# Eighteen unread matmuls per turn placed at four waits of TensorE around chain 1's cross scores

**Trace summary.** The page is one execution under the profiler, slowest core; times in us unless marked ns, Lnnn a source line. Parts: engine busy times, 40 slices in busy tenths (PEclk is TensorE's granted clock), DMA queues, the critical chain, the costliest instruction groups (busy, mean ns, idle before and its releaser), DMA issues.

```text
span 1639.5 us, 44802 instructions
## 1 busy us (share of the span) xinstructions
PE 1504.6 (92%) x17376; PEld 1349.8 (82%) x17376; DVE 1120.5 (68%) x2598; ACT 1100.7 (67%) x4968; POOL 667.6 (41%) x647
## 2 busy tenths in 40 slices
PE   6899998899988999899997999989998999989996
PEld 5689887799877998789976998869987899868995
DVE  5665667766676667776677666776677666776665
ACT  3656667577765777667776677657776577666774
POOL 1432235433453334543344344443345334453344
PEclk9899999999998999999999999999999999999999
DMA  7224342034311333223311333213332143212320
GB/s 257 97 73 148 115 157 89 24 110 129 117 57 56 121 97 101 66 68 127 119 64 53 117 118 99 83 43 102 117 117 66 46 130 105 78 53 79 117 65 14
DMA packets 54851, 155.49 MB, mean 95 GB/s; under 512 B 6384, under 2 KB 15216, under 8 KB 54640
## 3 DMA queue, kind: packets, MB, share of 16 engines
q1 hardware_dynamic: 54640, 152.63, 29.1%
HBM read 132.68 MB, written 19.92 MB: 93 GB/s over the span
## 4 chain that ended last, share of the span: by engine, by line
PE 74%; ACT 11%; DVE 10%; issue 3%; POOL 2%; SPq 0%; DMA 0%; POOLq 0%; ACTq 0%; DVEq 0%
PE ps_proj L909 24%; PE ps_proj L915 11%; PE ps_score L1065 9%; PE ps_turn L1075 9%; PE ps_proj L924 6%; ACT probs L723 6%; PE ps_out L1092 6%; DVE probs_t L890 4%; PE ps_proj L929 3%; PE ps_score L1055 3%; DVE neg_max L878 2%; ACT node_t L677 2%; PE ps_score L1075 1%; PE ps_proj L939 1%; POOL probs L642 1%
## 5 line engine op out<-in xcount | busy, mean ns | idle before, releaser
L723 ACT ACTIVATE probs<-ps_score,neg_max 128x128 f32<-128x128 f32 x2048 | 727.8, 391 | 252.5 <-DVE neg_max L878 250.8
L642 POOL TENSOR_TENSOR probs<-probs,inv_sum 128x512 f32<-128x512 f32 x512 | 532.4, 1044 | 891.3 <-DVE inv_sum L883 890.4
L723 ACT ACTIVATION_READ_ACCUMULATOR probs<-ps_score,neg_max 128x1 f32 x2048 | 472.8, 231 | 0.0
L878 DVE TENSOR_REDUCE neg_max<-ps_score 128x4 f32<-128x512 f32 x512 | 335.6, 679 | 90.3 <-PE ps_score L1065 89.8
L890 DVE COPY probs_t<-ps_turn 128x512 f32<-128x512 f32 x384 | 262.4, 683 | 131.8 <-PE ps_turn L1075 130.8
L1075 PE MATMUL ps_turn<-ident,probs 128*128 128x128 f32 x1536 | 244.7, 283 | 37.5 <-DVE probs_t L890 29.0
L909 PE MATMUL ps_proj<-node_t,w_in 128*128 128x256 f32 x1536 | 229.0, 291 | 12.4 <-ACT node_t L677 4.0
L1075 PEld LDWEIGHTS ps_turn<-ident,probs 128*128 128x128 f32 x1536 | 173.8, 143 | 68.0 <-POOL probs L642 47.1
L909 PEld LDWEIGHTS ps_proj<-node_t,w_in 128*128 128x128 f32 x1536 | 195.4, 189 | 32.0 <-issue 12.9
L1065 PEld LDWEIGHTS ps_score<-k_t,qh_t 32*128 32x128 f32 x4096 | 134.2, 196 | 32.4 <-issue 31.3
L1065 PE MATMUL ps_score<-k_t,qh_t 32*128 32x128 f32 x4096 | 159.0, 294 | 1.1 <-ACT qh_t L677 1.0
(11 more groups left out here) (109 smaller groups left out, 2113.5 us busy)
## 6 DMA issues: line engine op xcount, KB each, us to landing
w_in<-w_in_dram SPq DMA_DIRECT2D x126, 512.0 KB, 3.6
w_out<-w_out_dram SPq DMA_DIRECT2D x84, 512.0 KB, 3.8
w_in_dram<-w_in SPq DMA_DIRECT2D x18, 512.0 KB, 3.5
w_out_dram<-w_out SPq DMA_DIRECT2D x12, 512.0 KB, 4.7
ctx_t<-ctx_t_dram SPq DMA_DIRECT2D x16, 256.0 KB, 4.0
x_in<-x_dram SPq DMA_DIRECT2D x16, 256.0 KB, 2.8
out_dram<-result SPq DMA_DIRECT2D x16, 256.0 KB, 2.1
probs_t<-we_t_dram SPq DMA_DIRECT2D x14, 256.0 KB, 3.7
```

The costliest lines, as they stand in the source:

```text
L642: nc.gpsimd.tensor_tensor(p, p, bcast(inv_sum[:, u % 4, :], G, SEQ), ALU.mult).then_inc(signal["scaled"], 1)
L723: last = nc.scalar.activation(probs[:, u % PROBS, i, :], ps_score[j][:, i * SEQ:(i + 1) * SEQ], ACT.Exp, bias=neg_max[:, u % 4, i:i + 1], ...
L878: nc.vector.tensor_reduce(neg_max[:, u % 4, :], ps_score[j][:].rearrange("p (i k) -> p i k", i=G), AX_X, ALU.max, negate=True).then_inc(si ...
```

**Timings so far.**

| What | Value |
|---|---|
| median time of three executions | 1637.99 us (1637.5 to 1639.51) |
| profiled execution: own time, span | 1641.41 us, 1639.5 us |
| mean granted TensorE clock, as a share of full speed | 0.979 |
| TensorE matmuls busy | 1504.6 us, 92% |
| VectorE, ScalarE, GpSimd busy | 1120.5, 1100.7, 667.6 us |
| chain that ended last: TensorE, ScalarE, VectorE | 74%, 11%, 10% |
| TensorE (L1075, ps_score) waiting for GpSimd's scaling | 30.6 us in 24 waits, longest 2.7 |
| TensorE (L1075, ps_turn) waiting for VectorE's copies | 29.0 us in 41 waits, longest 0.9 |

**Reference program.**

```python
x = x + tanh(g_xattn[0]) * xattn(layernorm(x), ctx, ctx)      # cross attention, banded softmax
# gated node chain
for c in range(6):
    q = ew[c, 0] * (nodes[in_q] @ We[eq] + be[eq])
    k = ew[c, 1] * (nodes[in_k] @ We[ek] + be[ek])
    v = ew[c, 2] * (nodes[in_v] @ We[ev] + be[ev])
    nodes[c] = act_w[c] * mha(q, k, v, Wq[c], Wk[c], Wv[c], Wo[c]) + q
x = x + tanh(g_ffn[0]) * layernorm(nodes[5], ln_g, ln_b)
```

**Modification.** A new step kind `fill` is added to TensorE's list. `F10/10` stands for ten matmuls in stage 0 of chain 1. Each multiplies the identity by the 128x512 band mask into `ps_out`, the bank of the mix, at a time when nobody needs its contents: no step reads them, and the next mix overwrites them. The wait in the step is for `R/00`, which was already needed by steps before it. 18 matmuls are added per turn, 144 in all. The other edits keep the weight preparation at its places in the list.

```diff
 ORDERS = {
     "pe": """
-        S0/10 cross_out/01 T0/10 T1/10 S1/10 turn/01 T2/10 k/01 T3/10 qh/01 T4/10 T5/10 T6/10 T7/10 S0/01 M/10
+        S0/10 cross_out/01 F10/10 T0/10 T1/10 F2/10 S1/10 turn/01 T2/10 k/01 T3/10 qh/01 T4/10 T5/10 F3/10 T6/10
+        F3/10 T7/10 S0/01 M/10 cross_out/11 v/01 T0/01 ...
...
+    kind = name.rstrip("0123456789")
+    part = int(name[len(kind):] or 0)
...
+    counted = [n for n, st in enumerate(steps) if st.kind != "fill"] + [len(steps)]
     out, n = [], 0
-    for part, place in zip(parts, at):
+    for part, place in zip(parts, (counted[place] for place in at)):
...
+                elif st.kind == "fill":
+                    had = Step("mix", 1 - z, st.stage, 0, st.job)
+                    need(*at("out_taken", had._replace(kind="out_rest")))
+                    for n in range(st.part):
+                        nc.tensor.matmul(ps_out[:], ident_r[:], band_r[:].rearrange("p h k -> p (h k)"),
+                                         start=True, stop=True)
```

More of the change, by code:

```diff
@@ L57 @@
 STAGES = 1 + NODES
-NAMES = {"S": "scores", "X": "soft", "D": "scale", "T": "turn_p", "M": "mix", "R": "out_rest"}
+NAMES = {"S": "scores", "X": "soft", "D": "scale", "T": "turn_p", "M": "mix", "R": "out_rest",
+         "F": "fill"}
 ORDERS = {
     "pe": """
-        S0/10 cross_out/01 T0/10 T1/10 S1/10 turn/01 T2/10 k/01 T3/10 qh/01 T4/10 T5/10 T6/10 T7/10 S0/01 M/10
[L69 to L78, removed]
@@ new lines @@
+        S0/10 cross_out/01 F10/10 T0/10 T1/10 F2/10 S1/10 turn/01 T2/10 k/01 T3/10 qh/01 T4/10 T5/10 F3/10 T6/10
+        F3/10 T7/10 S0/01 M/10 cross_out/11 v/01 T0/01 k/02 T1/01 turn/11 T2/01 k/11 T3/01 qh/11 M/01 S0/11 v/11
+        edge/02 node_out/02 k/03 T0/11 T1/11 qh/02 k/12 T2/11 S0/02 T3/11 v/02 M/11 edge/12 T0/02 node_out/12 T1/02
+        k/04 qh/12 v/00 T2/02 S0/12 T3/02 v/12 M/02 edge/03 node_out/03 T0/12 T1/12 qh/03 v/13 T2/12 S0/03 T3/12
+        k/13 M/12 edge/13 node_out/13 T0/03 T1/03 qh/13 v/03 T2/03 S0/13 T3/03 v/14 M/03 edge/04 T0/13 node_out/04
@@ new lines @@
+        T1/13 k/14 qh/04 T2/13 v/04 S0/04 T3/13 k/05 M/13 edge/14 node_out/14 T0/04 T1/04 qh/14 k/06 T2/04 S0/14
+        T3/04 v/15 M/04 edge/05 node_out/05 T0/14 T1/14 qh/05 v/05 T2/14 S0/05 T3/14 k/15 M/14 edge/15 node_out/15
+        T0/05 T1/05 qh/15 v/06 T2/05 S0/15 T3/05 k/16 M/05 edge/06 node_out/06 T0/15 T1/15 qh/06 T2/15 S0/06 T3/15
+        edge/16 M/15 T0/06 node_out/16 T1/06 qh/16 T2/06 turn/00 S0/16 T3/06 keys/00 M/06 edge/07 last_out/07 T0/16
+        T1/16 turn_back/07 q/00 T2/16 S0/00 v/16 keys/10 T3/16 T0/00 turn/10 T1/00 M/16 S1/00 T2/00 edge/17 v/10
@@ L79 @@
+        T3/00 T4/00 last_out/17 T5/00 T6/00 turn_back/17 T7/00 q/10 M/00
     """,
@@ L121, in spell @@
     name, place = token.split("/")
-    kind, part = (name[:-1], int(name[-1])) if name[-1].isdigit() else (name, 0)
+    kind = name.rstrip("0123456789")
+    part = int(name[len(kind):] or 0)
     return Step(NAMES.get(kind, kind), int(place[0]), int(place[1]), part, 0)
```

**After the run.** Faster: a run takes 1.1% less time than it did.

The changed kernel took 1619.74 us in the median (1616.83 to 1621.05), against 1637.84 us before in the same session. The ratio is 0.9886, with a 95% interval of 0.9870 to 0.9902, so 18.1 us are gone.

What follows compares the result with a forecast made beforehand. The turn was taken as mostly TensorE's own chain: seven turns at 2.2 us give 15, three second drops perhaps 1 each, less about 2 for the first turn and some given back: net about 14, 1624 us, 1615 to 1634.

Steps and rivals of the forecast that it cites:

- The main cause: Ahead of chain 1's second cross scores TensorE starves, its clock falls near 1.2 GHz; fills keep it up, seven turns gaining 2.2 us.
- The second cross scores would take 2.3 us instead of 4.1: Chain 1's second cross scores at full clock: about 2.3 us instead of 4.1, so ScalarE resumes some 2.3 us earlier.
- The rest of the turn passes the gain on: Behind the second cross scores the turn is mostly TensorE's own chain, so seven turns at 2.2 us give 15 us.
- something given back later: Some gain is probably lost where a later wait takes over; no separate size, net about 14 us.
- Seven of eight turns have the wait; the first has none and pays 2 us: The drop follows the long wait in seven turns; the first turn lacks that wait and loses about 2 us to the fills.
- Three turns have a second drop: At the last turns of probabilities three turns show a second, smaller clock drop, worth perhaps 1 us each.
- A fill costs 0.28 us: In the long wait after chain 0's output projection ten fills need 2.8 us where 2.68 are free.
- An overrun at the first turn of probabilities is harmless: Running 0.1 or 0.2 us over at chain 1's first turn of probabilities costs nothing, since the second scores wait for ScalarE.
- All four places were counted on: Fills in four waits per turn: ten in 2.68 us, two in 0.66, three in each of two of about 0.88.

**Why the prediction was right, and which of its steps were not.**

The forecast was 1624 us with 1615 to 1634 as its range; 1619.74 were measured. It named the right cause and undersized the sum: a gain of 14 us was forecast and 18.1 measured. Of its terms one had the wrong sign, one wasn't there, and one came out right by luck.

**The main cause.** With the fills TensorE no longer falls to half its clock just before chain 1's second cross scores, at a place where ScalarE waits for it (5.23 us before, 2.96 after) and VectorE is busy less than half the time (2.40 of 5 us). The granted clock in the 5 us from 0.8 us before these scores was 0.50 to 0.66 in all eight turns, and became 1.00 in all eight. The band and score matmuls there went from 2.08 and 2.09 us to 1.18 and 1.17, and a turn with only this drop became 2.33 to 2.5 us shorter (160.48 to 158.15 in the second). With the two matmuls just ahead of these scores left as the only fills, the clock stayed up in six turns and fell in two, and just these two, each with a second drop behind, took 2.5 us longer. Eighteen fills as narrow as 32 columns left 1.65 us of the wait open and the clock fell in every turn: 1638.97 us, nothing gained. Executions of the kernel before the change show the same link, though not its direction: those with a mean clock of 0.975 or 0.976 took 1642.73 to 1645.08 us, those with 0.982 or 0.983 took 1634.60 to 1639.46.

The Trainium skill, "TensorE: Matmul & The Clock Gate", section "What's actually happening", puts it that the low clock is the default and that activity releases it; the traces agree for the kernels before and after, with 1.97 us busy of 5 ahead of a stretch at 0.53 and 4.28 of 5 ahead of one at 1.00. They don't show a busy time that decides: with only the two fills ahead of the scores TensorE was busy 1.97 of 5 us too, and the clock stayed at 1.00; with eighteen narrow ones it was busy 3.00 of 5, and the clock fell to 0.66.

The same page of the Trainium skill, "TensorE: Matmul & The Clock Gate", section "Terms", prices slow time at its length times the missing share of the clock. Estimated by that rule, (1 - 0.979) x 1639.5 = 34.4 us were lost before and (1 - 0.996) x 1616.8 = 6.5 after, a difference of 27.9. The traces show 22.7 of span, and the measurement decides. One reason can be read from them: part of the slow time holds waits for other engines. From 502.5 to 507.5 us in the third turn before the change TensorE was busy only 3.13 of 5 us, at a granted clock of 0.89.

**Point by point.**

- *The second cross scores would take 2.3 us instead of 4.1, and ScalarE would resume 2.3 us earlier.* Right: 2.21 us from the band matmuls' start to the next step, against 4.03, and 2.28 us earlier.
- *The rest of the turn passes the gain on, with something given back later.* The first half is right: 2.28 us gained at ScalarE became 2.33 us for the turn. The second was wrong: from these scores to chain 0's first scores behind them every one of turns 2 to 7 took 158.10 to 158.19 us, so nothing was given back, where about 2 us had been taken off.
- *Seven of eight turns have the wait; the first has none and pays 2 us.* This step failed, and it is the largest miss: about 4.4 us of the sum. It was read off the cross scores at 34 to 46 us, which are chain 0's, taken ahead of the first turn. Chain 1's come at 62.49 us, with a wait of 2.54 us behind them and the clock at 0.50. The first turn gained 2.39 us.
- *Three turns have a second drop, about 1 us each.* Two had one in the profiled execution; they gained 3.85 and 3.72 us, so about 1.5 us more than a turn with the first drop alone. Two times 1.5 is three times 1: the term was right by luck. A turn with a shorter first drop gained 1.56.
- *A fill costs 0.28 us, so ten overrun the wait of 2.68 us slightly.* The size was off. Ten took 2.45 us from the first start to the last end, and twenty 4.74, so one more costs 0.23. They ended 0.38 us before the step behind them was ready. The short fills were undersized instead: two took 0.71 us where 0.56 had been put, and three 0.95 where 0.85 had, and they still fitted, with waits of 0.19 and 0.17 us left.
- *An overrun at the first turn of probabilities is harmless, since the second scores wait for ScalarE.* Wrong, though it didn't matter here. With twenty fills instead of ten that turn of probabilities came 1.73 us later, the scores 1.67 us later in every turn, and the kernel took 1632.34 us, 12.6 more than the change. ScalarE waited 1.62 us for that very step, because the fourth unit's exponentials reuse the probability buffer that it frees.
- *All four places were counted on.* They are not all needed. With the ten matmuls of the long wait alone the kernel took 1621.97 us; with the two ahead of the second cross scores alone, 1624.73; with the six behind those scores alone, 1636.30. The parts don't add up (15.9, 14.2 and 2.6 us against 18.1), since the first two act on the same drop. The six act on the second one: it came in two of eight turns before the change, with the ten matmuls alone and with the two alone, and in no turn of the full change, without the ten, with twenty in their place, or with the six alone.

The 18.1 us are a difference of medians; the two traces differ by 22.7 us of span, of which 21.0 lie in the eight stretches behind the second cross scores.

**What stays open.** What decides whether the clock falls isn't shown: why the two matmuls alone prevent the drop in six turns of the profiled execution and not in the other two, why the same waits have a second drop behind them in two turns and not in the other six, and why it is one turn in one execution and another in the next. Neither is it shown whether ten is the best number. No run put other work than matmuls of 512 or 32 columns there.

**What to carry to other kernels.**

Look for stretches where TensorE's granted clock falls just ahead of a step for which the other engines idle. Matmuls that nothing reads, in a free bank, can hold the clock through the wait, and here they gained 1.1% for 144 extra matmuls beside 17376; try the smallest fill next to the critical step first. Size a fill by the wait that it sits in, and find out what the step behind it frees: an overrun of ten matmuls cost 12.6 us of the 18.1 gained. Number the iterations before reading a row, since work taken ahead of the first one looks just like it.

**What the runs showed of the hardware.**

- Two matmuls of 512 columns (0.71 us) at the end of a stretch with a wait of 2.69 us were enough to keep the granted clock at 1.00 in six turns of eight. Without them, waits of 2.20 to 2.68 us had been followed by a drop in all eight turns.
- The busy time of TensorE in the 5 us ahead doesn't tell whether the clock will fall: after 1.97 us it was 0.53 before the change and 1.00 with only two fills, and after 3.00 us, with eighteen fills of 32 columns, it was 0.66.
- Two waits of 0.88 us in a row were followed by a drop in two turns of eight before the change (the third and the seventh), in two with ten matmuls in the long wait alone (the first and the last), and in two with only two matmuls ahead of the scores (the second and the fifth). With three matmuls of 512 columns in each of these two waits there was none.
